# Attention over 4096 pixels: whole fp32 probabilities for 53 of the 2048 key tiles

## The edit

Of the key tiles, 53 are treated "whole": tiles 7, 11 and 20 in the blocks 0 to 6 of the first batch, and tiles 5, 12, 19 and 26 in the last block of each of the eight batches. For a whole tile there is no second exponential, no `probs_low` step and no pair of fp32r products; one plain fp32 matmul takes `probs` and the values (whose bits are read as fp32). The `probs_low` buffers and three semaphores count the remaining tiles only.

```diff
--- before.py
+++ after.py
@@ -1,3 +1,4 @@
+import itertools
 import math
 
 import concourse.bass as bass
@@ -38,6 +39,18 @@
     return [(j + 1, t + KEYTILES - NEXT)] if j + 1 < BLOCKS else []
 
 
+def whole(n):
+
+    kb, t = n // KEYTILES, n % KEYTILES
+    if kb % BLOCKS == BLOCKS - 1:
+        return t in WHOLE_LAST
+    return kb < BLOCKS and t in WHOLE_FIRST
+
+
+
+WHOLE_LAST, WHOLE_FIRST = (5, 12, 19, 26), (7, 11, 20)
+SPLITS = list(itertools.accumulate((not whole(n) for n in range(BATCH * BLOCKS * KEYTILES)), initial=0))
+SPLIT_TILES = [n for n in range(BATCH * BLOCKS * KEYTILES) if not whole(n)]
 SETUP_STEPS = 6
 
 FIRST = 1
@@ -442,10 +455,13 @@
             def split_probs(b, j, t):
 
                 n = (b * BLOCKS + j) * KEYTILES + t
-                pool.wait_ge(probs_high_ready, n + 1)
-                if not (isinstance(n, int) and n < NL):
-                    pool.wait_ge(probs_used, n - NL + 1)
-                nc.gpsimd.tensor_tensor(probs_low[:, t % NL, :], probs[:, t % NE, :],
+                if whole(n):
+                    return
+                i = SPLITS[n]
+                pool.wait_ge(probs_high_ready, i + 1)
+                if i >= NL:
+                    pool.wait_ge(probs_used, SPLIT_TILES[i - NL] + 1)
+                nc.gpsimd.tensor_tensor(probs_low[:, i % NL, :], probs[:, t % NE, :],
                                         raw(probs_high[:, t % NE, :]), ALU.subtract).then_inc(probs_low_ready, 1)
 
             def lat_low_step(b, j):
@@ -541,9 +557,14 @@
                 act.wait_ge(scores_ready, n + 1)
                 if started:
 
-                    act.wait_ge(probs_low_ready, n - NE + 1)
+                    if whole(n - NE):
+                        act.wait_ge(probs_used, n - NE + 1)
+                    else:
+                        act.wait_ge(probs_low_ready, SPLITS[n - NE + 1])
                     act.wait_ge(probs_added, n - NE + 1)
                 nc.scalar.activation(probs[:, t % NE, :], score_bank[t % 2][:, :], ACT.Exp).then_inc(probs_ready, 1)
+                if whole(n):
+                    return
                 if started:
                     act.wait_ge(probs_used, n - NE + 1)
                 nc.scalar.activation(probs_high[:, t % NE, :], score_bank[t % 2][:, :], ACT.Exp)\
@@ -915,6 +936,13 @@
                 product(g, w_g_split, x_low, stop=True).then_inc(g_ready, 1)
                 if not first:
                     first_search(b, j - 1, 3)
+
+            def exp_done(n):
+
+                if whole(n):
+                    pe.wait_ge(probs_ready, n + 1)
+                else:
+                    pe.wait_ge(probs_high_ready, SPLITS[n + 1])
 
             def score(b, j, t):
 
@@ -1044,7 +1072,7 @@
                     pe.wait_ge(values_ready, (b + 1) * BLOCKS + FIRST)
                     for t in range(LEAD):
                         if t >= 2:
-                            pe.wait_ge(probs_high_ready, kb * KEYTILES + t - 1)
+                            exp_done(kb * KEYTILES + t - 2)
                         score(b, 0, t)
                 for t in range(KEYTILES):
                     n = kb * KEYTILES + t
@@ -1055,7 +1083,7 @@
                     beside_tile(t, "search")
                     ahead = t + LEAD
                     if ahead < KEYTILES or not last:
-                        pe.wait_ge(probs_high_ready, n + LEAD - 1)
+                        exp_done(n + LEAD - 2)
                         if ahead < KEYTILES:
                             score(b, j, ahead)
                         else:
@@ -1063,14 +1091,19 @@
                     beside_tile(t, "scores")
                     if t == 0:
                         pe.wait_ge(sums_copied, kb + FIRST)
-                    pe.wait_ge(probs_high_ready, n + 1)
-                    mm(sum_bank[:, :], values[:, t, :], probs_high[:, t % NE, :], start=t == 0, stop=False)
+                    exp_done(n)
+                    if whole(n):
+                        mm(sum_bank[:, :], raw(values[:, t, :]), probs[:, t % NE, :],
+                           start=False, stop=False).then_inc(probs_used, 1)
+                    else:
+                        mm(sum_bank[:, :], values[:, t, :], probs_high[:, t % NE, :], start=t == 0, stop=False)
                     beside_tile(t, "high")
                     for to, i in beside[1:]:
                         search(b, to, i)
-                    pe.wait_ge(probs_low_ready, n + 1)
-                    mm(sum_bank[:, :], values[:, t, :], probs_low[:, t % NL, :],
-                       start=False, stop=t == KEYTILES - 1).then_inc(probs_used, 1)
+                    if not whole(n):
+                        pe.wait_ge(probs_low_ready, SPLITS[n + 1])
+                        mm(sum_bank[:, :], values[:, t, :], probs_low[:, SPLITS[n] % NL, :],
+                           start=False, stop=t == KEYTILES - 1).then_inc(probs_used, 1)
                     beside_tile(t, "low")
 
             def finish(b):
```

## What the kernel has to compute

```python
def conv1x1(x, w):
    return jnp.einsum('bchw,oc->bohw', x, w * (1.0 / np.sqrt(w.shape[1])))
def casual_attention(q, k, v):
    score = jax.nn.softmax(jnp.einsum('bcn,bcm->bnm', q, k), axis=-1)
    return jnp.einsum('bnm,bcm->bnc', score, v)
th, ph, g = (conv1x1(feature_map, w).reshape(8, 64, 4096) for w in (w_theta, w_phi, w_g))
lat = casual_attention(th, ph, g).reshape(8, 64, 64, 64)      # 4096 keys: nearly all the work
sa_out = gamma_sa * conv1x1(lat, w_o) + feature_map
enc = conv1x1(sa_out, w_theta).reshape(8, 64, 4096)
lat2 = casual_attention(enc, phi_c, phi_c).reshape(8, 64, 64, 64)   # 256 concepts
out = gamma_moca * conv1x1(lat2, w_o) + sa_out
```

## Baseline

| what | value |
|---|---|
| time, median of 3 runs | 3630.67 us (3626.41 to 3632.70) |
| the profiled execution: its own time, its span | 3630.51 us, 3628.7 us |
| busy share of the span, PE / DVE / ACT / POOL | 94% / 87% / 76% / 79% |
| busy in 195 to 240 us (first batch), PE / DVE / ACT / POOL | 44.42 / 44.38 / 38.15 / 44.24 of 45 us |
| busy in 1440 to 1480 us (a middle block of a later batch) | 40.00 / 39.40 / 32.85 / 37.37 of 40 us |
| busy in 1668 to 1708 us (the last block of a batch) | 39.49 / 26.56 / 35.10 / 39.94 of 40 us |
| one block in the first batch (GpSimd's `parts` steps at 189.96 and 232.07 us) | 42.1 us |
| GpSimd, `probs_low` step, 128 x 512 | 2048 times, mean 1304 ns |
| ScalarE, one exponential, 128 x 512 | 2 x 2048 times, mean 602 and 600 ns |

### One profiled run, no edit

How to read it: one execution, slowest core, us unless ns; L and a number is a source line. 1 busy time by engine, 2 the same in 40 slices (tenths; PEclk the granted TensorE clock), 3 DMA queues, 4 the chain that set the end, 5 groups by cost and what they waited for, 6 DMA issues and landing times.

```text
span 3628.7 us, 52732 instructions
## 1 busy us (share of the span) xinstructions
PE 3418.1 (94%) x15816; PEld 2661.9 (73%) x15816; DVE 3150.3 (87%) x5296; ACT 2758.8 (76%) x5121; POOL 2854.2 (79%) x2244
## 2 busy tenths in 40 slices
PE   6999999999999989999999999999999999999863
PEld 5777677777788777887778877887778877788652
DVE  7999689996999879997899968999799987999642
ACT  5888778887788868887788877888778886888720
POOL 2999769995899948998599976999589994899800
PEclk9999999999999999999999999999999999999976
DMA  4000120003222241223322232222412223222276
GB/s 132 7 10 11 43 71 21 21 18 95 66 73 73 71 129 53 70 70 93 104 73 74 72 102 84 71 70 68 137 57 74 73 70 106 60 72 72 78 233 223
DMA packets 263885, 281.30 MB, mean 78 GB/s; under 512 B 144048, under 2 KB 144560, under 8 KB 263600
## 3 DMA queue, kind: packets, MB, share of 16 engines
q1 hardware_dynamic: 263600, 277.92, 25.3%
HBM read 168.82 MB, written 100.66 MB: 74 GB/s over the span
## 4 chain that ended last, share of the span: by engine, by line
PE 75%; DVE 7%; POOL 6%; issue 5%; DMA 3%; ACT 2%; SPq 1%; ACTq 0%; POOLq 0%; DVEq 0%
PE score_bank L921 11%; PE sum_bank L1072 11%; PE sum_bank L1067 11%; PE score_bank L925 11%; PE max_bank L855 10%; POOL probs_low L448 5%; PE score_bank L887 4%; PE side_bank L887 3%; PE side_bank L984 3%; DVE total_bank L740 2%; DVE tile_max L688 1%; DMA resid<-in_x 1%; PE side_bank L875 1%; PE side_bank L995 1%; PE side_bank L938 1%
## 5 line engine op out<-in xcount | busy, mean ns | idle before, releaser
L448 POOL TENSOR_TENSOR probs_low<-probs,probs_high 128x512 fp32r<-128x512 f32 x2048 | 2615.4, 1304 | 268.3 <-PE sum_bank L1072 167.9
L546 ACT ACTIVATE probs<-score_bank 128x512 f32<-128x512 f32 x2048 | 1232.5, 602 | 401.9 <-PE score_bank L925 304.3
L688 DVE TENSOR_REDUCE tile_max<-max_bank 128x1 f32<-128x512 f32 x1920 | 1298.5, 680 | 83.8 <-PE max_bank L855 76.6
L740 DVE TENSOR_TENSOR total_bank<-total_bank,probs 128x512 f32<-128x512 f32 x1856 | 1278.9, 689 | 50.1 <-ACT probs L546 36.1
L549 ACT ACTIVATE probs_high<-score_bank 128x512 fp32r<-128x512 f32 x2048 | 1229.1, 600 | 0.0
L1072 PE MATMUL sum_bank<-probs_low,values 128*128 128x512 f32 x2048 | 838.6, 409 | 22.8 <-POOL probs_low L448 18.7
L921 PE MATMUL score_bank<-queries,keys_high 128*128 128x512 f32 x2048 | 844.6, 412 | 6.6 <-ACT probs_high L549 5.0
L1067 PE MATMUL sum_bank<-probs_high,values 128*128 128x512 f32 x2048 | 821.5, 401 | 0.5 <-ACT sums_t L521 0.4
L925 PE MATMUL score_bank<-queries_shift,keys_low 128*128 128x512 f32 x2048 | 813.6, 397 | 0.5
L855 PE MATMUL max_bank<-keys_high,search_q 128*128 128x512 f32 x1792 | 724.3, 404 | 13.5 <-DVE tile_max L688 13.5
L1072 PEld LDWEIGHTS sum_bank<-probs_low,values 128*128 128x128 f32 x2048 | 385.7, 188 | 185.2 <-POOL probs_low L448 118.1
(11 more groups left out here) (153 smaller groups left out, 3249.1 us busy)
## 6 DMA issues: line engine op xcount, KB each, us to landing
x_in<-in_x SPq DMA_DIRECT2D x64, 1024.0 KB, 5.5
resid<-in_x SPq DMA_DIRECT2D x56, 1024.0 KB, 5.5
out<-resid SPq DMA_DIRECT2D x56, 1024.0 KB, 5.1
lat_scratch<-parts SPq DMA_DIRECT2D x128, 128.0 KB, 2.4
side_split<-lat_scratch SPq DMA_DIRECT2D x120, 128.0 KB, 3.0
mix_scratch<-parts SPq DMA_DIRECT2D x120, 128.0 KB, 2.7
side_split<-mix_scratch SPq DMA_DIRECT2D x96, 128.0 KB, 3.0
search_q<-queries SPq DMA_DIRECT2D x64, 128.0 KB, 4.3
```

The lines of the kernel that those rows point to most:

```text
L448: nc.gpsimd.tensor_tensor(probs_low[:, t % NL, :], probs[:, t % NE, :], raw(probs_high[:, t % NE, :]), ALU.subtract).then_inc(probs_low_re ...
L546: nc.scalar.activation(probs[:, t % NE, :], score_bank[t % 2][:, :], ACT.Exp).then_inc(probs_ready, 1)
L688: nc.vector.reduce_max(out, searched[:, :], AX.X).then_inc(max_taken, 1)
L740: nc.vector.tensor_tensor(total[:, :] if t == KEYTILES - 1 else total_bank[:, :], total_bank[:, :], probs[:, t % NE, :], ALU.add).then_inc ...
```

## Forecast, written ahead of the run

GpSimd was taken to bound the last blocks, then TensorE in six of them, and VectorE the other first-batch blocks; 11, 4.5 and 3.5 us make 19 us, with 3 us more 22 us: 3609 us, between 3597 and 3621 us.

## On the chip

Change in run time: -0.43%.

The kernel with the change took 3612.87 us (median of 5 runs, 3611.94 to 3617.37) against 3630.01 us for the kernel before beside it: a ratio of 0.9957 with a 95% interval of 0.9946 to 0.9968, so 0.43% faster, about 16 us. The forecast was 3609 us. The profiled execution took 3611.94 us with a span of 3610.1 us. All ratios here are of fast executions alone: two of ten with whole tiles in the last blocks alone took 4736 and 4753 us, and one of ten with the first addition split took 9543 us, and these three are left out.

A forecast was written before the change was run, and what follows sets the result against it.

The forecast's parts named there:

- GpSimd is the limit of a last block, and the limit moves to TensorE: Last block of a batch: GpSimd's 41.8 us falls to 36.8 us with four whole tiles, below TensorE's 39.8 us.
- A whole tile costs TensorE 0.37 us more: Each whole tile: one fp32 matmul, estimated at 0.83 us, replaces two products of 0.23 us, 0.37 us more on TensorE.
- The last block of a later batch gains 1.8 us, since TensorE needs 38.3 us for it and 1.5 us for the whole tiles: Last blocks of six batches: TensorE at 39.8 us sets the limit; about 1.8 us gained each after small stalls, 11 us together.
- The last block of the first batch gains 4.5 us, that of the second 3.5 us: Those two last blocks have no or half the side steps, so TensorE stays below GpSimd; gains of 4.5 and 3.5 us.
- In the other blocks of the first batch VectorE becomes the limit, 0.4 us a block: Seven first-batch blocks: three steps leave GpSimd, VectorE stays as the limit; only 0.4 us a block, 3 us in all.
- The strongest way to a slower kernel: All changed blocks: TensorE already ends the waits, so 53 tiles at 0.37 us add 20 us, 3650 us; chance of slower 0.04.

## Afterwards

### Why the total held and three of its terms did not

The change made the kernel 0.43% faster (ratio 0.9957, 0.9946 to 0.9968), 3612.87 us where 3609 us was forecast. **The main cause: GpSimd is relieved of 53 subtractions in blocks where it set the pace, which alone is worth 1.0%, and TensorE takes back somewhat more than half of it, since a plain fp32 matmul is 0.39 us longer than the two fp32r products it replaces, 53 times.** With the subtractions dropped and TensorE's work left as it was, the kernel took 3593.26 us (ratio 0.9904, 0.9888 to 0.9921); with the longer matmul alone and the subtractions kept, 3634.51 us (1.0019, 1.0010 to 1.0029). Part of the gain came by a way that the forecast did not have: in the first batch one VectorE addition a block had been kept waiting beside GpSimd. Taken away by itself, without any whole tile, that wait was worth 0.16% (ratio 0.9984, 0.9974 to 0.9994), and together with the change it added almost nothing more (0.9952, 0.9937 to 0.9967), as that addition was already shorter in most blocks with the change: 1.6 us in place of 2.87 us in four of six, 1.30 in place of 6.28 us in the last.

- *GpSimd is the limit of a last block, and the limit moves to TensorE.* Right in the main. Nineteen subtractions without a gap became runs of one to four, most of them ended by a wait for TensorE of 0.5 to 0.8 us, and TensorE's longer matmuls lengthened the block by nearly their full price (41.5 against 40.0 us). In its last tiles TensorE still waits for GpSimd, as told below.
- *A whole tile costs TensorE 0.37 us more.* The size is right (0.86 us against 0.46 us by the distance of starts, and 0.39 us a tile in the length of the blocks: 40.92 against 39.74 us with three tiles), but by luck. I had scaled it from eight fp32 matmuls of 65 columns in 0.84 us, 1.6 ns a column. The trace records each fp32 matmul twice, 53 as 106 records, and the kernel has four matmuls there, so a matmul of 65 columns takes 0.21 us, 3.2 ns a column, and the same scaling to 512 columns would have given 1.65 us. Two slips cancel: the count of matmuls was twice too high, and a short matmul costs about twice as much a column as the long one (0.86 us for 512 columns is 1.7 ns a column).
- *The last block of a later batch gains 1.8 us, since TensorE needs 38.3 us for it and 1.5 us for the whole tiles.* This step failed: it gained 0.4 us (41.9 to 41.5 us). The relief itself was only 1.9 us, since with TensorE's work unchanged the block still took 40.0 us. I had got 38.3 us by subtracting the search matmuls from a middle block, and put the time left for stalls at almost nothing. But the last block has no scores of a next block to fill its last three tiles, and there TensorE waits for GpSimd (0.96 and 0.26 us in one block). With the fourth whole tile moved from 26 to 30, where it stands in that tail, the block fell to 40.4 us. These six missing score matmuls (1.4 us) belong in the subtraction too, which then gives 37.0 us for TensorE and 38.5 us with whole tiles: the block of 41.5 us took 3.0 us more, of which the tail explains 1.1 us and the rest stays open.
- *The last block of the first batch gains 4.5 us, that of the second 3.5 us.* They gained 5.3 and 0.5 us. The first was near for a wrong reason. Most of it came from VectorE's first addition of the block, which reads two tiles from SBUF and had taken 6.28 us while GpSimd ran without a gap; after it TensorE was idle for 2 us and its clock fell to 1.2 GHz for 3.4 us. With that addition turned into a copy and an addition with one SBUF input, and no whole tiles at all, the block fell from 44.3 to 40.7 us; whole tiles on top of that brought 2.0 us. That the addition was short with the change (1.30 us) is not explained by gaps of GpSimd, which ran 14 steps without one around it; with whole tiles in the last blocks alone it took 6.30 us again and the block 43.8 us. The second batch's last block had no long addition: the relief was 2.1 us there (39.8 us with TensorE's work unchanged, from 41.9), and the longer matmuls took 1.6 us of it back. The Trainium skill, "SBUF — State Buffer", section "SBUF: two separate sides", says that a VectorE instruction with two SBUF inputs and a GpSimd instruction that reads SBUF take one port pair exclusively, each for its whole length. The runs agree: where the copy had taken the first tile, the addition of the second, with one SBUF input, took 0.69 to 0.70 us in every block of the first batch. In these runs it was kept out over up to five GpSimd steps in a row.
- *In the other blocks of the first batch VectorE becomes the limit, 0.4 us a block.* This step failed. They gained 0.95 us each over six blocks (0.46 us of it where the waiting addition became short), and with TensorE's work unchanged they took 39.7 us, 2.4 us less than before. VectorE's 98% busy share held such long additions (2.87 us, of which 1.25 us were waiting) and slack: at 39.74 us a block VectorE was busy for 39.25 us of it with the same operations. TensorE was the limit after the change: busy 40.92 of 40.92 us, and each of its three longer matmuls lengthened the block by its full 0.39 us.
- *The strongest way to a slower kernel: TensorE ends the waits in all these blocks, so that 53 tiles add 20 us.* The price was nearly exact, 21 us (for the wrong reason told above), but it is due only where GpSimd is relieved too; alone it cost 7 us.

So that the total held was in part luck, by errors that partly cancel: 3 us too little in the first batch (10.6 us in its eight blocks, for 7.5), 11.5 us too much in the last blocks of the other batches (3.0 us for 14.5), and 5.0 us of the profiles' difference outside the blocks that I had summed.

What stays open: 4.1 us of the profiles' difference lie in the seven stretches of projection stage and first block of a batch, which hold no whole tile. Their sum was 795.5 to 797.2 us in the four profiled kernels that drop subtractions in both places, and 801.3 to 807.6 us in the four others, so the difference goes with the change, but no run shows by which way. For the 1.8 us in the second batch the clock fits: it was at half for 6.8 us of that stretch in the first four kernels, which took 111.7 to 112.3 us, and for 9.8 to 10.2 us in the others, which took 113.6 to 114.6 us. Open too is what decides whether the clock falls after a pause, and what decides how many GpSimd steps the addition waits.

### What to carry to other kernels

When a change moves work from the engine that sets the pace to a second one that is nearly full, price both halves apart: the relief and the new load each by a kernel that does one alone. The load looked harmless alone (0.2% slower) and ate more than half of the relief once the pace was free. A limit worked out by subtracting work from another stage is a floor: count both stages' instructions in the trace first, and add the end of the stage, where nothing is left to fill waits. Before scaling a price from a profile's records, check how many records one instruction makes. And a busy share near 100% on VectorE beside a GpSimd without gaps may be waiting: compare the same instruction's shortest and longest record.

### What the runs showed of the hardware that was not expected

- A plain fp32 matmul of 128 x 128 by 512 columns is two matmul records and two weight loads and takes 0.86 us, against 0.23 us for an fp32r one.
- A VectorE addition with two SBUF inputs, 128 x 512, beside GpSimd steps of about 1.27 us that followed each other without a gap, took anything from 1.30 to 6.28 us (1.6 and 2.87 us most often, which are one GpSimd step apart). With one SBUF input it took 0.69 us. The profile's waits don't show this: it stands in the instruction's own duration as busy time.
- After a pause of 2.05 us without matmuls TensorE ran at 1.2 GHz for 3.4 us in the kernel before (busy again from 392.1 us, granted clock back at 1.00 from 396 us). In the kernel with the longer matmul alone, an equal pause of 2.05 us left the granted clock at 1.00, and the block took 42.78 us in place of 44.31 us. In two other kernels a pause of 2.04 us came with 6.8 us at 1.2 GHz (granted clock 0.92 over the block).
